# Layer 0's products in five blocks a chunk instead of nine

**Profiler page.** How to read it: one execution, slowest core, us unless ns; L and a number is a source line. 1 busy time by engine, 2 the same in 40 slices (tenths; PEclk the granted TensorE clock), 3 DMA queues, 4 the chain that set the end, 5 groups by cost and what they waited for, 6 DMA issues and landing times. The chain is left out here.

```text
span 1137.9 us, 17493 instructions
## 1 busy us (share of the span) xinstructions
PE 1095.9 (96%) x4502; PEld 766.0 (67%) x4502; DVE 859.8 (76%) x1508; ACT 902.4 (79%) x3242; POOL 689.9 (61%) x612
## 2 busy tenths in 40 slices
PE   1899999999999999999999999999999999999999
PEld 0675666676767767676667866666676876667755
DVE  3596989788886578888786577878788567878960
ACT  1586688898886689898988589888888678889951
POOL 6888888876685447767585365858676522333320
PEclk9999899999999999999999999999999999999999
DMA  7746433334344333333344523233343523212020
GB/s 226 194 96 152 96 86 77 87 76 105 89 111 116 103 94 77 86 77 86 81 109 106 149 68 93 64 88 90 84 110 91 149 76 84 75 37 86 1 111 0
DMA packets 53495, 107.80 MB, mean 95 GB/s; under 512 B 11505, under 2 KB 25201, under 8 KB 52498
## 3 DMA queue, kind: packets, MB, share of 16 engines
q1 hardware_dynamic: 36994, 87.71, 29.2%
q10 hardware_dynamic: 8208, 16.86, 4.8%
q0 software_dynamic: 8192, 2.11, 2.2%
HBM read 102.44 MB, written 4.20 MB: 94 GB/s over the span
## 5 line engine op out<-in xcount | busy, mean ns | idle before, releaser
L532 ACT ACTIVATE batch_sb<-y_act_ps,x0t_sb 128x128 f32<-128x128 f32 x3040 | 812.3, 435 | 147.7 <-PE y_act_ps L869 140.4
L416 POOL TENSOR_TENSOR acc<-acc 128x768 f32<-128x768 f32 (+2 forms) x192 | 245.8, 1280 | 326.2 <-DVE acc L736 284.2
L709 DVE SCALAR_TENSOR_TENSOR batch_sb<-y_dve_ps,x0t_sb,batch_sb 128x128 f32<-128x128 f32 x1024 | 287.2, 343 | 189.9 <-PE y_dve_ps L869 186.5
L402 POOL DMA_INDIRECT xg<-in_table,rows_chunk x256 | 346.0, 1351 | 71.3 <-issue 64.0
L865 PE MATMUL y_act_ps<-w1h,x1h 128*128 128x512 f32 x768 | 350.6, 456 | 7.4 <-DVE x1l L651 3.2
L869 PE MATMUL y_act_ps<-w1h,x1l 128*128 128x512 f32 x768 | 301.9, 393 | 0.0
L867 PE MATMUL y_act_ps<-w1l,x1h 128*128 128x512 f32 x768 | 300.8, 392 | 0.0
L772 PE MATMUL acc<-z,w_sb 128*128 128x512 f32 x510 | 241.7, 594 | 1.6 <-DVE z L642 1.6
L736 DVE TENSOR_TENSOR acc<-acc,batch_sb 128x1536 f32<-128x1536 f32 x120 | 214.4, 1786 | 7.4 <-DVE batch_sb L709 0.6
L865 PEld LDWEIGHTS y_act_ps<-w1h,x1h 128*128 128x128 f32 x768 | 144.7, 188 | 76.8 <-ACT batch_sb L532 27.9
L867 PEld LDWEIGHTS y_act_ps<-w1l,x1h 128*128 128x128 f32 x768 | 145.1, 189 | 47.9 <-issue 24.2
(11 more groups left out here) (82 smaller groups left out, 619.8 us busy)
## 6 DMA issues: line engine op xcount, KB each, us to landing
xs<-x_scratch SPq DMA_DIRECT2D x256, 256.0 KB
w_sb<-in_w ACTq DMA_DIRECT2D x52, 256.0 KB, 3.5
g_sb<-in_w SPq DMA_DIRECT2D x2, 2048.0 KB, 12.8
xg<-in_table,rows_chunk POOLq DMA_INDIRECT x256, 5.4
x_scratch<-xg SPq DMA_DIRECT2D x64, 64.0 KB
xi<-x_scratch SPq DMA_DIRECT2D x30, 128.0 KB
xs<-x_scratch SPq DMA_DIRECT2D x30, 128.0 KB
batch_sb<-in_w ACTq DMA_DIRECT2D x3, 1024.0 KB, 7.0
```

Of the source, the lines that this page charges most:

```text
L402: nc.gpsimd.indirect_dma_start(out=xg[:, s, j * DIM:(j + 1) * DIM], out_offset=None, in_=table, in_offset=bass.IndirectOffsetOnAxis(ap=row ...
L416: nc.gpsimd.tensor_tensor(acc[:, par, 0:width, :], acc[:, par, 0:width, :], acc[:, par, width:2 * width, :], ALU.add).then_inc(folded, 1)
L532: last = nc.scalar.activation(batch_sb[:, b, i, n * H:(n + 1) * H], y_act_ps[i][:, n * H:(n + 1) * H], ACT.Copy, scale=scale_of(par, q, f))
L709: last = nc.vector.scalar_tensor_tensor(out=slot, in0=y_dve_ps[j % 2][:, n * H:(n + 1) * H], scalar=scale_of(par, q, f), in1=slot, op0=ALU ...
```

**Timings so far.**

- time, median of 3 runs: 1139.01 us (1136.37 to 1139.78)
- profiled execution: 1139.68 us, span 1137.9 us
- PE busy: 1095.9 us (96%), 4502 instructions
- PE weight loads busy: 766.0 us (67%)
- ACT busy: 902.4 us (79%)
- DVE busy: 859.8 us (76%)
- POOL busy: 689.9 us (61%)
- layer-0 products, L772: 510 records, 241.7 us, 594 ns each
- granted TensorE clock, mean: 0.997

**Reference program.**

```python
e = stack([tbl_f[ids[:, f]] for f in range(64)], axis=1)   # 512 x 64 x 16, float32
x_vec = e
for W, b in [(W0, b0), (W1, b1), (W2, b2)]:                # 128 outputs each
    z = einsum('bhd,bfd->bhfd', x_vec, e)                  # h = 64, 128, 128; f = 64
    x_vec = einsum('oc,bcd->bod', W, z.reshape(B, h * f, d)) + b[None, :, None]
    outs.append(x_vec.sum(axis=2))
h = concatenate([concatenate(outs, axis=1), dense_ctx], axis=1)   # 512 x 400
h = maximum(h @ W_top1 + b_top1, 0); h = maximum(h @ W_top2 + b_top2, 0)
y = h @ W_top3
```

**Change tried.** The table of the layer-0 items now holds tuples: item 0 after unit 1, items 1 and 2 after unit 6, items 3 and 4 after unit 16, items 5 and 6 after unit 28, items 7 and 8 after unit 44. Items 1 to 8 have two tiles each, item 0 has one. The first chunk's own table keeps its places. Nothing is changed on the other engines.

```diff
-ITEM_AFTER = {1: 0, 6: 1, 11: 2, 16: 3, 22: 4, 29: 5, 37: 6, 44: 7, 51: 8}
+ITEM_AFTER = {1: (0,), 6: (1, 2), 16: (3, 4), 28: (5, 6), 44: (7, 8)}
...
-FIRST_ITEM_AFTER = {41: 0, 43: 1, 45: 2, 47: 3, 49: 4, 52: 5, 54: 6, 57: 7, 59: 8}
+FIRST_ITEM_AFTER = {41: (0,), 43: (1,), 45: (2,), 47: (3,), 49: (4,), 52: (5,), 54: (6,), 57: (7,), 59: (8,)}
...
                     if k != NCHUNK - 1 and u in item_after:
-                        if k == 0 and item_after[u] == 0:
+                        if k == 0 and item_after[u][0] == 0:
                             pe.wait_ge(x1_first_summed, 1)
-                        if item_after[u] == 0:
+                        if item_after[u][0] == 0:
                             pe.wait_ge(x1_summed, at(g, c, 1, 1))
-                        use_item(g, c, item_after[u])
+                        for r in item_after[u]:
+                            use_item(g, c, r)
```

**Estimate beforehand.** TensorE was taken to set the time. Four stream changes fewer in each of 14 chunks, at 0.02 us, give 1.1 us, with waits hardly moving; the forecast was 1137.7 us, 1.3 us under before, between 1133.5 and 1141.

**Outcome.** Change in run time: +1.6%.

Six runs of the changed kernel have a median of 1156.26 us (1152.08 to 1158.65), six of the kernel before 1136.73 us (1134.98 to 1139.78). The ratio is 1.0161, 95% interval 1.0143 to 1.0179; between the medians it is 19.5 us.

A forecast was written before the change was run, and what follows sets the result against it.

The forecast's parts named there:

- within 0.3%: Whole kernel: the changed time stays within 0.3% of the time before; chance 0.61.
- ScalarE starts the long stretch behind them about as loaded as before: Behind units 45 to 51: these come 1.7 us later, offset by the vanished 0.5 us wait for layer 0's end.
- The total of weight-load waits for ScalarE: TensorE's weight loads wait for ScalarE only 1.8 us in 62 us; the waits hardly move.
- The supply: Layer-0 products stay in supply: the multiply for item 4 would end at 527.6, wanted only at 529.4.
- The rival: Stretches of 10 to 21 units fill ScalarE's banks, 3.4 us blocks run it dry: 7 us lost, 1145 us; slower: 0.14.
- slower: Whole kernel: the change makes it slower, beyond the within-0.3% case; chance 0.14.
- The gain: TensorE, 14 chunks: four changes of stream fewer in each, 0.02 us per block, 1.1 us in all.

**Why the prediction was wrong.**

The forecast was 1137.7 us with "within 0.3%" as the likeliest outcome; measured was 1156.26 us against 1136.73, a ratio of 1.0161.

**The main cause is ScalarE.** It evicts three of every four units of layer 1 from three PSUM banks, at 1.05 us each in a run without a pause (15.72 us for 15 of them), so 3.1 us for four units, where TensorE makes four units in 2.74 us. Only the other work of TensorE lets ScalarE catch up. With the last layer-0 item moved from unit 51 to unit 44, 21 units follow without one, and TensorE waits there for banks: 1.51 us in units 52 to 63 against 0.53 us, in each of ten chunks. In the kernel before, moving that one item, and nothing else, made it slower by 0.94% (1149.27 against 1137.71 us). In the changed kernel, moving it back gave 1147.42 us in place of 1156.26. With an eviction of 0.69 us per unit (one scale in place of four, so three of four scales are left out) the loss in these units is nil in either order. How much of it is due to the long block, how much to the 21 units and how much to `x1h`, which ScalarE also makes in that stretch (0.7 us), no run parts.

**The step that failed: "ScalarE starts the long stretch behind them about as loaded as before."** The forecast saw that units 45 to 51 come 1.7 us later, and set against it that ScalarE no longer waits for the end of layer 0. But that wait was 0.54 us, and of the 1.7 us most was idleness: ScalarE had emptied its three banks during the block of 3.4 us and stood still 2.02 us instead of 0.88. It takes up unit 45 1.71 us later and catches up only the 0.54 us and some tenths, so it enters the run from unit 52 about 0.8 us more loaded, 1.74 us behind TensorE instead of 0.90. In a run in which it is the slower engine, that debt is paid by TensorE. The total of weight-load waits for ScalarE, 1.8 us in 62 us, was read as a sign of slack. But 1.3 of the 1.8 us lie between 502 and 513 us, behind unit 51: the banks were full already at the end of the chunk.

The Trainium skill, Perfetto Trace Analysis, section "Matmuls", says that independent groups should rotate through different PSUM banks so that an eviction overlaps the next group's products. This trace agrees, and shows a limit: three full banks are at most 3.1 to 3.2 us of work for ScalarE, and a block of 3.4 us is longer than that; ScalarE stood still 2.02 us there. Section "Optimization Strategy" of the same page of the Trainium skill says that a consistent bubble on the engine that should be saturated can mean too little buffer space; here the bubble is in the distance of 1.03 us between units that go to ScalarE, where 0.68 us is TensorE's own pace. No run has more banks, so whether a fourth would close it isn't shown.

**A step that wasn't there: VectorE's operand for layer 2.** The supply was judged for the layer-0 items, in a steady chunk, and there it held: TensorE waited for `z` 2.6 us in the whole run. What came late was `x0bd`. VectorE starts a multiply, a sum and `x0bd` from unit 7, and with items 1 and 2 both behind unit 6 it starts them later against unit 14, where TensorE wants the result: in chunk 1 there are 4.9 us between the two instead of 6.5. In the other chunks of this trace that was room enough. In chunk 1 the three operations fell under GpSimd's sums and took 3.49, 2.55 and 0.67 us, where they take 1.21, 1.75 and 0.42 without them. TensorE stood still 2.9 us and then worked at a granted clock of 0.50 for 6 us: 5.4 us lost in one chunk. With items 1 and 2 apart again, the other pairs kept, these units of chunk 1 took 0.89 us instead of 6.74, and the kernel 1149.70 us. The pairing makes this stall likely and not certain: by their clocks, two of the six runs of the changed kernel (1152.08 and 1153.41 us at a mean clock of 1.000) had no fall of the clock.

**The rival had the right mechanism and the wrong size.** The prediction named this very loss as the strongest way to the other side, ScalarE's three banks filling in long stretches and running dry in the blocks, at 0.5 us in each of 14 chunks and 1145 us, and it gave "slower" a chance of 0.14. It measured 1.25 us in ten chunks, 0.98 of them behind unit 51. In the three chunks with layer-2 weights, counted in it as well, units 52 to 63 took 7.3, 7.7 and 8.9 us against 7.9, 8.0 and 8.0. Their extra products come between the units and would give ScalarE its time, but that is argued and not tested.

**The gain was real and small.** Forecast was 0.02 us for each block saved, 1.1 us in the run (the forecast time then took 1.3 us off). With ScalarE's lighter eviction in both orders, and in the chunks without a late `x0bd`, the new order takes 3.74 us where the old one takes 3.92, 0.18 us less, or 0.04 us for each of four blocks. Over 14 chunks that would be 2.5 us. The term was right in kind; it could never have paid for the waits.

By timed ratios, the parts of the change come to 0.2% for the two middle pairs alone (1140.04 against 1136.45 us), another 0.6% when items 1 and 2 are paired too (1147.42 against 1137.71, ratio 1.0077), or another 1.0% when 7 and 8 are (1149.70 against 1136.45, ratio 1.0120). Together 1.8%, near the 1.6% measured, within the intervals. Not settled is the whole time of the pair of kernels with the light eviction: 1129.20 us in the old order and 1136.22 in the new one. Some 4 of these 7 us stand in their traces, from the late `x0bd` in chunk 1; the rest is open.

**What to carry to other kernels.**

Filler products for TensorE are also resting time for the engine that evicts: put them where that engine is behind, and not into blocks longer than its banks can feed it. To judge a move, follow the evicting engine's backlog from block to block, at both ends; a small total of waits says little of how much room is left; look where in the chunk the waits lie. And a product moved earlier delays everything that starts from the units behind it, so check each operand that such a unit sets off, in the early chunks as well as in the steady ones. Where two profiled runs are set side by side, look for a stall that only one of them has by accident, as the kernel before had one of 3.17 us here, before its difference is put down to the change.

**What the runs showed of the hardware.**

- VectorE's `tensor_tensor` on 1024 columns took 1.21 us, and 3.49 us where it overlapped GpSimd's sums (125.90 to 131.63 us); the 1536-column sum took 1.75 us, and 2.55 and 3.38 us under such sums. The Trainium skill, SBUF — State Buffer, section "Who interferes with whom", says that a VectorE instruction with two SBUF inputs contends with a GpSimd instruction that reads SBUF. The trace agrees in this case.
- Behind a standstill of TensorE of 2.86 us, up to 132.06 us, the granted clock was 0.50 from 132 to 138 us and 0.94 from 138 to 140. Behind one of 2.33 us, up to 135.28 us, in the kernel with item 8 put back it was 0.73 from 136 to 138 us and 0.50 from 138 to 140. Behind one of 3.17 us, up to 115.71 us, in the kernel before it was 0.50 from 116 to 120 us. The Trainium skill, TensorE: Matmul & The Clock Gate, section "What's actually happening", has these two levels as 1.2 and 2.4 GHz, set by how busy the engine has been; the start distances of 0.42 and 0.23 us agree.
- Changing between float32 and the faster type cost TensorE next to nothing, 0.02 to 0.04 us a block: 0.02 by one pair of blocks in the kernel before, 0.04 by chunks of 3.92 and 3.74 us with nine and five blocks.
